# Masks of the second attention written over 64 lanes instead of 128, neighbouring score banks on opposite halves

### What is the reference?

```python
q = _layernorm(q, q_gamma, q_beta)
k = _layernorm(k, k_gamma, k_beta)
scores = jnp.einsum('bhqd,bhkd->bhqk', q, k) / math.sqrt(D)   # D = 8
row = jnp.arange(s)[:, None]
col = jnp.arange(s)[None, :]
masked = (col > row) | (row - col >= WINDOW)                  # WINDOW = 64
scores = jnp.where(masked[None, None], -jnp.inf, scores)
attn = jax.nn.softmax(scores, axis=-1)
out = jnp.einsum('bhqk,bhkd->bhqd', attn, v)
```

### What does the change do?

The masks are no longer made by an identity over all 128 lanes. A tile `fold` holds the 64x64 identity four times (`fold[p, j] = 1` where p and j agree modulo 64), and both halves of the lanes of the mask tiles now hold the same 64-row pattern (`maskQ[0]`: the first 64 queries of a sequence, `maskQ[1]`: any later 64). A mask is thus a product over 64 lanes: even banks take lanes 0 to 63, odd banks lanes 64 to 127. For odd tiles it is one product per bank, as before; for even tiles, whose halves have different patterns, it is two. Query masks of even tiles: two products 64 lanes to 64 outputs, 512 columns each, on opposite halves of the lanes. Key masks of even tiles: two products of 256 columns each, on the same lanes. For key masks the mask is now the stationary operand and `fold` the moving one. GpSimd's making of the masks changes accordingly, once per run.

```diff
+            nc.gpsimd.tensor_tensor(const.fold[:].rearrange("p (a q) -> p a q", a=2), bc(ident[:, 0:QW].unsqueeze(1), [P, 2, QW]),
+                                    bc(ident[:, QW:2 * QW].unsqueeze(1), [P, 2, QW]), ALU.add)
...
-            whole = const.maskK[0][:, QW:2 * QW], const.maskK[1][:, 0:QW], const.maskK[1][:, QW:2 * QW]
-            for m in whole:
+            first, other = ([m[:, a * QW:(a + 1) * QW] for a in range(2)] for m in const.maskK)
+            for m in other:
...
+        self.fold = sb("c_fold", [P, P], BF16)
...
+            def query_mask(t, g):
+                scores = PA[:, g].rearrange("p (r k) -> p r k", r=R)
+                if t:
+                    at = slice(QW * (g % 2), QW * (g % 2) + QW)
+                    nc.tensor.matmul(scores, const.fold[at, :], bc(const.maskQ[1][at].unsqueeze(1), [QW, R, P]),
+                                     start=True, stop=False, skip_group_check=True)
+                else:
+                    for c in range(2):
+                        at = slice(QW * ((g + c) % 2), QW * ((g + c) % 2) + QW)
+                        out = slice(QW * c, QW * c + QW)
+                        nc.tensor.matmul(scores[out], const.fold[at, out], bc(const.maskQ[c][at].unsqueeze(1), [QW, R, P]),
+                                         start=True, stop=False, skip_group_check=True)
+
+            def key_mask(t, g):
+                scores = PA[:, g].rearrange("p (r q) -> p r q", r=R)
+                at = slice(QW * (g % 2), QW * (g % 2) + QW)
+                if t:
+                    nc.tensor.matmul(scores, const.maskQ[1][at, :], bc(const.fold[at].unsqueeze(1), [QW, R, P]),
+                                     start=True, stop=False, skip_group_check=True)
+                else:
+                    for c in range(2):
+                        nc.tensor.matmul(scores[:, :, QW * c:QW * c + QW], const.maskQ[c][at, :],
+                                         bc(const.fold[at, 0:QW].unsqueeze(1), [QW, R, QW]),
+                                         start=(c == 0), stop=False, skip_group_check=True)
...
-                    nc.tensor.matmul(PA[:, g].rearrange("p (r k) -> p r k", r=R), identb[:],
-                                     bc(const.maskQ[t][:].unsqueeze(1), [P, R, P]), start=True, stop=False, skip_group_check=True)
+                    query_mask(t, g)
...
-                    nc.tensor.matmul(PA[:, g].rearrange("p (r q) -> p r q", r=R), identb[:],
-                                     bc(const.maskK[t][:].unsqueeze(1), [P, R, P]), start=True, stop=False, skip_group_check=True)
+                    key_mask(t, g)
```

More of the change, by code:

```diff
@@ L428, in _ @@
             pool.wait_ge(mask_own, 2)
-            whole = const.maskK[0][:, QW:2 * QW], const.maskK[1][:, 0:QW], const.maskK[1][:, QW:2 * QW]
-            for m in whole:
+            first, other = ([m[:, a * QW:(a + 1) * QW] for a in range(2)] for m in const.maskK)
+            for m in other:
                 nc.gpsimd.affine_select(out=m, in_=m, compare_op=ALU.is_ge, fill=NEG, base=-1, pattern=[[-1, QW]],
                                         channel_multiplier=1).then_inc(mask_own, 1)
-            pool.wait_ge(mask_own, 5)
-            for m in whole:
+            pool.wait_ge(mask_own, 4)
+            for m in other:
                 nc.gpsimd.affine_select(out=m, in_=m, compare_op=ALU.is_ge, fill=NEG, base=QW, pattern=[[1, QW]],
                                         channel_multiplier=-1).then_inc(masks_made, 1)
-            m = const.maskK[0][:, 0:QW]
-            nc.gpsimd.affine_select(out=m, in_=m, compare_op=ALU.is_ge, fill=NEG, base=0, pattern=[[1, QW]],
-                                    channel_multiplier=-1).then_inc(masks_made, 1)
+            for m in first:
+                nc.gpsimd.affine_select(out=m, in_=m, compare_op=ALU.is_ge, fill=NEG, base=0, pattern=[[1, QW]],
+                                        channel_multiplier=-1).then_inc(masks_made, 1)
             pool.wait_ge(att_turned, NQ)
```

### What did one profiled run look like?

One profiled execution on the slowest core, in us unless ns is written; L12 is line 12 of the kernel. 1 busy time (PEld: TensorE's weight loads), 2 busy tenths in 40 slices (PEclk: granted clock), 3 DMA queues, 4 the chain that ended last, 5 costly groups with the idle time before them and its releaser, 6 DMA issues. The chain is left out here.

```text
span 885.5 us, 27816 instructions
## 1 busy us (share of the span) xinstructions
PE 738.8 (83%) x9152; PEld 598.9 (68%) x9153; DVE 768.6 (87%) x1369; ACT 541.6 (61%) x1607; POOL 347.1 (39%) x350
## 2 busy tenths in 40 slices
PE   3997899999999879992469999999999947666675
PEld 2876899999999879981236666666665524555554
DVE  6779999999999999977959998999976546999995
ACT  4265778887788767871347777777776513344342
POOL 4048888888886001226777654451000000000000
PEclk9998999999999989995569999999999977999996
DMA  8914587787877857631111111110000000000000
GB/s 301 398 52 135 184 251 223 223 237 217 249 229 226 250 173 221 183 105 40 47 48 54 42 42 36 30 39 13 3 4 3 4 1 0 19 13 18 13 19 18
DMA packets 90556, 96.52 MB, mean 109 GB/s; under 512 B 12658, under 2 KB 63538, under 8 KB 90418
## 3 DMA queue, kind: packets, MB, share of 16 engines
q1 hardware_dynamic: 62354, 41.77, 15.5%
q10 hardware_dynamic: 19872, 36.18, 13.9%
q0 software_dynamic: 8192, 16.79, 5.9%
HBM read 65.34 MB, written 29.36 MB: 107 GB/s over the span
## 5 line engine op out<-in xcount | busy, mean ns | idle before, releaser
L414 POOL DMA_INDIRECT slot_x<-X,slot x128 | 188.3, 1471 | 77.6 <-DVEq L875 38.9
L725 ACT ACTIVATE z_hid<-banks,z_b1T 128x128 f32<-128x128 f32 x576 | 164.5, 374 | 31.4 <-PE banks L582 15.7
L593 PE MATMUL banks<-z_w2T,z_hid 128*128 x1152 | 154.1, 278 | 3.5 <-ACT z_hid L725 3.4
L582 PE MATMUL banks<-z_xT,z_w1s 128*128 128x128 f32 x1152 | 155.4, 279 | 0.0
L593 PEld LDWEIGHTS banks<-z_w2T,z_hid 128*128 128x128 f32 x1152 | 140.6, 193 | 5.5 <-issue 4.8
L582 PEld LDWEIGHTS banks<-z_xT,z_w1s 128*128 128x128 f32 x1152 | 143.4, 196 | 0.1
L1117 POOL DMA_INDIRECT Q<-slot_y,slot x120 | 116.6, 972 | 39.2 <-issue 34.0
L1368 DVE TENSOR_REDUCE a_mx<-banks 128x4 f32<-128x512 f32 x128 | 79.5, 683 | 32.0 <-PE banks L1155 29.8
L1311 ACT ACTIVATE a_PT<-banks 128x512 f32<-128x512 f32 x128 | 66.1, 603 | 22.0 <-PE banks L1175 22.0
L1303 ACT ACTIVATE a_ln<-a_mv,a_eps 128x33 f32<-128x33 f32 x36 | 11.6, 323 | 83.6 <-DVEq L1433 83.6
L1717 PE MATMUL banks<-K,f_xqT 128*128 128x352 f32 x128 | 45.7, 506 | 11.7 <-DVE f_hid L1638 11.2
(11 more groups left out here) (275 smaller groups left out, 1636.8 us busy)
## 6 DMA issues: line engine op xcount, KB each, us to landing
z_w1s<-in_w1T ACTq DMA_DIRECT2D x138, 256.0 KB
slot_x<-z_yo SPq DMA_DIRECT2D x18, 512.0 KB, 8.2
z_xin<-slot_x SPq DMA_DIRECT2D x144, 64.0 KB
slot_y<-z_yo SPq DMA_DIRECT2D x144, 64.0 KB
z_w2T<-in_w2T SPq DMA_DIRECT2D x4, 1024.0 KB, 13.6
XN<-in_L_attn_x SPq DMA_DIRECT2D x4, 512.0 KB, 6.0
slot_x<-X,slot POOLq DMA_INDIRECT x128
X<-in_L_attn_x SPq DMA_DIRECT2D x4, 512.0 KB, 8.4
```

The costliest lines, as they stand in the source:

```text
L414: nc.gpsimd.indirect_dma_start(out=slot_x, out_offset=bass.IndirectOffsetOnAxis(ap=slot[:, t, k:k + 1].bitcast(U32), axis=0), in_=X[:, t], ...
L582: last = nc.tensor.matmul(PA[:, UP[j % len(UP)], f * P:(f + 1) * P], w1s[:, j % NWB, f * P:(f + 1) * P], xT[:, j // 2 % 3, (j % 2) * P:(j ...
L593: last = nc.tensor.matmul(PA[:, 3 + u % 2, (j % 2) * D:(j % 2 + 1) * D], hid[:, j % NHID, f * P:(f + 1) * P], w2T[:, bass.ds(e, 1), f * D: ...
L725: last = nc.scalar.activation(hid[:, j % NHID, f * P:(f + 1) * P], PA[:, UP[j % len(UP)], f * P:(f + 1) * P], ACT.Gelu, bias=b1T[:, bass.d ...
```

### What were the times without the change?

| | |
|---|---|
| time, median of 3 runs | 886.0 us (884.95 to 888.16) |
| the profiled execution: time / span | 887.24 us / 885.5 us |
| TensorE busy, whole span | 738.8 us (83%) |
| VectorE busy, whole span | 768.6 us (87%) |
| ScalarE busy, whole span | 541.6 us (61%) |
| one stretch of the second attention, 520 to 540 us: TensorE / VectorE / ScalarE busy | 19.81 / 18.28 / 15.54 us of 20 |
| later in it, 660 to 680 us: TensorE / VectorE / ScalarE busy | 18.75 / 12.54 / 15.21 us of 20 |
| granted TensorE clock, 460 to 700 us | 1.00 (of 2.4 GHz) |

### Did it help?

Change in run time: -0.57%.

The changed kernel takes 882.6 us (median of 20 runs) against 887.8 us of the kernel before in the same comparison: ratio 0.9943, 95% interval 0.9928 to 0.9957. It is faster, by 0.6% or about 5 us, roughly half of what was forecast. The profiled execution has a span of 882.8 us. What follows by tile is read from one execution of each kernel; their spans differ by 2.7 us (885.5 and 882.8), the medians by 5.2.

The account below looks back on a forecast made before the run. TensorE, in order and almost full, was taken to bound the second attention, with VectorE close behind. Key masks (6.6 us) and 32-lane products (3 us) sum to 9.6 us, giving 876.4, rounded to 877 us; range 868 to 885.

Parts of the forecast that it names:

- products on opposite halves of the lanes run side by side: Second attention's masks: half-lane products of neighbouring banks overlap, so four masks take about 0.55 us instead of about 1.1 us.
- the key masks: Key masks of the second attention: about 12 of 32 tiles gain the full 0.55 us each, 6.6 us in all.
- the query masks: Query masks of the second attention: the last one starts when ScalarE lets it, so pairing brings almost nothing.
- the products on 32 lanes: Products following the masks: can start beside a half-lane last mask, 0.1 us for two uses of 32 tiles, half effective: 3 us.
- ceiling: VectorE caps the gain: its whole idle time behind the score products is 12.1 us in the profiled stretch.
- The rival for slower: Half-lane products don't overlap; even tiles' eight query masks add 64 products, 17.5 us, giving 903 us; chance of slower 0.09.

### Why the gain was half of the forecast

**The main cause.** The second attention is paced by one closed round of the four score banks: scores, four maxima (2.48 us), key mask, key scores, four exponentials (2.06 us), query mask. TensorE's program puts all four masks of a use ahead of its first score product, so the loops of the four banks are not independent but run as one. The floor of this round was 7.84 us per tile before the change and is 7.84 us after, because of four masks only the last one lies on it, and that one starts when its own bank is released: there is nothing left to pair it with. What pairing can win is only the time by which TensorE comes late to this round. Over 29 rounds of the profiled execution the kernel before spent 236.7 us against a floor of 29 x 7.84 = 227.4 us, so at most 9.3 us were to be had, and 7.2 of them stood in the two hand-overs that hold masks (29.2 us, against 29 x 0.76 on the floor). The change got 3.8 us of them in its profiled execution, and the measured time fell by about 5 us (0.9943, interval 0.9928 to 0.9957). Two kernels show it outright. With the last mask of the four left out of the kernel before, it took 0.9919 of the time and an undisturbed round fell to 7.24 us; with the other three left out, three times as much mask work, it took 1.0021 of the time (0.9993 to 1.0050), no gain at all.

**Right: products on opposite halves of the lanes run side by side, and that makes the gain.** The eight key products of an even tile keep TensorE busy for 0.73 us, and 1.06 us when the masks of all banks are put on the same half. In that arrangement the kernel took 1.0038 of the time before (1.0012 to 1.0065) instead of 0.9943. The Trainium skill ("TensorEngine Tiling (Array Packing)", Tiling Modes) lists two independent tiles of 64 rows; the trace agrees, with 0.73 us against 1.06.

**Wrong in size: the key masks, forecast at 6.6 us, gave 2.2.** The forecast took 12 of 32 tiles as not waiting for their maxima and gave each the whole saving of 0.55 us. That a wait was not counted does not make a tile late by the whole length of the masks. In five of the tiles (2, 6, 12, 14, 16) the last key mask came only 0.1 to 0.2 us late, so that was all they could give back. In those where TensorE came really late, such as the tile that wrote its masks back to back from 525.91 us, the way from the first mask to the subtraction fell from 0.97 us (525.91 to 526.88) to 0.55 us (606.69 to 607.24 in the profile after), 0.42 us and not 0.55. And TensorE is still late in six even tiles, by pauses of 0.3 to 0.9 us in the weighted sums ahead; their cause was not shown. Before:

```profile
525.91 1.04 PE L1165 MATMUL banks<-K,identb 128*128 128x512 bf16 x4
...
526.88 0.40 PE L1169 MATMUL banks<-a_MT,K 32*128 32x512 bf16 x4
```

After:

```profile
606.69 0.61 PE L1165 MATMUL banks<-K 64*128 64x256 bf16 x8
...
607.24 0.39 PE L1197 MATMUL banks<-a_MT,K 32*128 32x512 bf16 x4
```

**Wrong: the query masks were forecast to give almost nothing, and gave 1.8 us.** That every set waits somewhere for ScalarE was read as if the last mask always waited. In fourteen tiles the first three were still under way when the last exponential ended, and the scores came 0.50 us behind it; after the change it is 0.37 us in the odd ones. Before:

```profile
519.64 2.07 ACT L1311 ACTIVATE a_PT<-banks 128x512 f32<-128x512 f32 x4
...
520.92 0.49 PE L1238 MATMUL banks<-K,a_attT 128*128 128x128 f32 x2
...
521.25 1.03 PE L1148 MATMUL banks<-K,identb 128*128 128x512 bf16 x4
...
522.21 1.21 PE L1155 MATMUL banks<-a_KT,a_QT 32*64 32x128 f32 x64
```

After:

```profile
520.37 2.06 ACT L1339 ACTIVATE a_PT<-banks 128x512 f32<-128x512 f32 x4
...
521.65 0.49 PE L1266 MATMUL banks<-K,a_attT 128*128 128x128 f32 x2
...
522.08 0.80 PE L1148 MATMUL banks<-K 64*128 64x512 bf16 x4
...
522.81 1.21 PE L1184 MATMUL banks<-a_KT,a_QT 32*64 32x128 f32 x64
```

The exponentials end at 521.71 and 522.43 us, the scores start 0.50 and 0.38 us later. The four masks got shorter by 0.23 us (1.03 to 0.80), but 0.10 us of it went in a cost that the forecast did not have: behind the projection (L1238, L1266), which works on 128 lanes, the first mask starts 0.43 us after it (521.65 to 522.08) instead of 0.33 (520.92 to 521.25). In the query masks of all tiles from 3 to 27 it is the same: 0.21 us instead of 0.11, counted from the projection's last record. With the masks of all banks on the same lanes, where those of odd tiles cannot pair, the scores of most odd tiles came 0.60 us behind the exponential.

**Wrong: the products on 32 lanes do not start beside the last mask.** Forecast at 3 us, with 0.1 us per use that was worked out from no row, it gave nothing: where the last mask waits for its bank, the subtraction and the scores start 0.37 to 0.39 us behind the release, before and after, and the weight load of the scores stands idle for 0.23 us behind the mask in both. The Trainium skill has the rule that was missed: "Changing tiling mode (not just tile) drains the TensorE" ("TensorEngine Tiling (Array Packing)", Key Properties). The trace agrees in that a 64-lane mask starts 0.10 us later behind the 128-lane projection than a 128-lane mask did, and in that the first 32-lane product comes no earlier behind a half-lane mask: 0.07 us ahead of the mask's modelled end, before and after (522.21 against 521.25 + 1.03 us, 522.81 against 522.08 + 0.80 us). No run here separates the drain from other causes of the 0.23 us.

**Wrong ceiling.** VectorE's idle time behind the scores (12.1 us in 200 us) was taken as the cap. The cap that held is the time above the round's floor: 9.3 us over 29 rounds, 7.2 us of it at the masks, and the forecast of 9.6 us asked for more than all of it.

**The rival for slower did not come.** That half-lane products would not overlap and the even tiles' eight query masks would cost 17.5 us more: with the masks of neighbouring banks kept from pairing, the kernel lost 0.4% against the kernel before. There the two query products of one bank in an even tile still ran side by side (96 of 385 ns each in 13.5 us), so a kernel without any overlap was not measured.

### What carries over to other kernels?

Where buffers go round several engines, find the round that takes the same time in every undisturbed cycle (here 7.84 us, late in the stage), and ask which instance of the work that you shorten lies on it: of four equal products behind four releases only the last counts, and the others pay only by the amount that the engine is late. Add up that lateness over all cycles before forecasting, where the shortened work stands; it is the whole prize. Take off what the new form costs against the work ahead of it (here 0.10 us per tile). To test it cheaply, leave out the last instance in one kernel and all the others in a second.

### What was not expected of the hardware?

A mask that comes alone behind its release, with none ahead of it, makes a hand-over of 0.45 us, against 0.38 us behind three others, so that taking work away lengthened the round from 7.84 to 7.99 us. Its weight load starts 0.12 us behind the release, that of a last mask behind three others 0.05 to 0.06 us; why was not tested.

A mask over 64 lanes starts 0.10 us later behind a 128-lane product than a mask over 128 lanes does (0.21 against 0.11 us from that product's start), which takes nearly half of the 0.23 us that pairing saves at the query masks of a tile.

TensorE's granted clock at the start of this stage differs between profiled executions: from 460 to 465 us it was 1.00 (2.4 GHz) in that of the kernel before and 0.66 (part 1.2, part 2.4 GHz) in that after, with TensorE busy for 4.68 and 4.58 of 5 us, and tile 0 ended 1.5 us later. All other profiles showed 0.50 to 0.67 there and took 8.7 to 9.6 us from the first scores of tile 1 to the last exponential of tile 0, where that of the kernel before took 7.4; as two of them were of the kernel before with masks left out, this seems to go with the execution and not with the change. It is a third of the gain under study, and a reason to compare rounds inside the stage and not one span with another.
